# A reordered slot, joint norm factors and a new start in a gated cross-attention kernel

### What does this kernel compute?

```python
def _layernorm(x): return (x - mean(x)) / sqrt(var(x) + 1e-5)
# x (64, 256, 256), ctx (64, 77, 256), mask (64, 256, 77)
q = einsum('bsd,od->bso', _layernorm(x), W) + b
logits = einsum('bqd,bkd->bqk', q, ctx) + (1.0 - mask) * -1e9
attn = einsum('bqk,bkd->bqd', softmax(logits), ctx)
x = x + tanh(g_xattn[0]) * attn
x = x + tanh(g_ffn[0]) * einsum('bsi,oi->bso', _layernorm(x), sign(w_ffn))
```

### What was edited?

TensorE's slot is reordered: transposes of x of row t+1 first (they came just before the feed-forward product), then the transposes of the probabilities, logits with the transposes of x1, values, projection, feed-forward. In the feed-forward product both high parts come before both low parts, and only the low ones wait for VectorE. ScalarE takes the feed-forward scale first, then the copy of the probabilities, the copy of x_t, the high part, exp, m and the scaling of x. VectorE takes y, both moments, the reciprocal, logits, keys, low part, x1. The factor tanh(g) is applied in ScalarE's copy of the probabilities, so the product c1 on VectorE is gone. GpSimd adds eps and takes the power for two norms at once (128x4 in place of two of 128x2), after y and neg_mask. Slots 0 and 1 are written out as a start of their own, with x_t copied in halves by two engines, an early Exp on ScalarE, half of the sum of W there, and a later load of w_ffn.

```diff
 # GpSimd
+            def add_eps(i, kinds):
+                pool.tensor_tensor(ve[:, i, kinds], st[:, i, kinds, :, 2], eps[:, kinds], ALU.add).then_inc(ve_done, 1)
+            def power(i, kinds, k):
+                pool.wait_ge(ve_done, k)
+                pool.tensor_tensor(rstd[:, i, kinds], ve[:, i, kinds], minus_half[:, kinds],
+                                   ALU.pow).then_inc(rstd_done, 1)
             def slot(t0, r):
-                if exists(t0, r + 3):
-                    add_eps(st1, ve1, (r + 3) % R, t + 4, stats1_done, ve1_done)
-                    power(ve1, rstd1, (r + 3) % R, t + 4, ve1_done, rstd1_done)
-                    shift((r + 3) % R, t + 4)
+                if exists(t0, r + 1):
+                    pool.wait_ge(mask_loaded[(r + 1) % N // 2], landed(t0, r + 1))
+                    at_least(pool, logits_done, t)
                 if exists(t0, r - 3):
                     pool.tensor_tensor(y[:, i, T - 1], ffn_scaled[:, (r - 3) % 2], x1[:, i, T - 1],
                                        ALU.add).then_inc(y_last_done, 1)
-                if exists(t0, r - 2):
-                    add_eps(st2, ve2, i, t - 1, stats2_done, ve2_done)
-                    power(ve2, rstd2, i, t - 1, ve2_done, rstd2_done)
 ...
                 if exists(t0, r + 1):
                     negmask(r + 1)
+                if exists(t0, r + 3):
+                    pool.wait_ge(stats1_done, t + 4)
+                if exists(t0, r - 2):
+                    pool.wait_ge(stats2_done, t - 1)
+                if kinds.start < kinds.stop:
+                    add_eps(r % R, kinds)
+                    power(r % R, kinds, t + 4)
+                    pool.wait_ge(rstd_done, t + 4)
+                if exists(t0, r + 3):
+                    shift(r + 3, t + 4)
+                if exists(t0, r - 2):
+                    pool.tensor_tensor(c2[:, (r - 2) % R], rstd[:, r % R, 1], gate_ffn[:],
+                                       ALU.mult).then_inc(c2_done, 1)
 # ScalarE
             def slot(t0, r):
-                if exists(t0, r - 1):
-                    act.activation(p_t[:, (r - 1) % 2], pt_ps[0:K, 0:S], ACT.Copy).then_inc(pt_done, 1)
 ...
                 if exists(t0, r - 3):
                     act.activation(ffn_scaled[:, (r - 3) % 2], ffn_ps[T - 1][:, 0:D], ACT.Copy,
                                    scale=c2[:, (r - 3) % R, T - 1:T]).then_inc(ffn_scaled_done, 1)
+                if exists(t0, r - 1):
+                    transposed_p(t0, r - 1)
 ...
+                if exists(t0, r + 1):
+                    transposed_x(t0, r + 1)
                 if exists(t0, r - 2):
                     act.activation(x1_hi[:, r % 2], x1t_ps[:], ACT.Copy).then_inc(hi_done, 1)
                 if exists(t0, r):
+                    exps(t0, r)
 ...
-                if exists(t0, r + 1):
-                    transposed_x(t0, r + 1)
                 if exists(t0, r + 3):
+                    scale_rows(t0, r + 3)
+            pipeline(act, slot, 2)
 # VectorE: y; stats2, stats1; reciprocal; logits; keys; x1_lo; x1
-                    dve.tensor_tensor(c1[:, i], recip[:, i], gate_attn[:], ALU.mult).then_inc(c1_done, 1)
 # TensorE
             def slot(t0, r):
                 t = t0 + r
+                late = isinstance(t, int) and t == 2
+                if exists(t0, r + 1) and not late:
+                    transpose_x(t0, r + 1)
                 if exists(t0, r - 1):
+                    transpose_p(t0, r - 1)
 ...
-                if exists(t0, r + 1):
-                    transpose_x(t0, r + 1)
                 if exists(t0, r - 2):
-                    pe.wait_ge(lo_done, t - 1)
+                    pe.wait_ge(hi_done, t - 1)
 ...
-                    for j in range(T):
-                        for n, part in enumerate((x1_hi, x1_lo)):
+                    for n, part in enumerate((x1_hi, x1_lo)):
+                        if n == 1:
+                            pe.wait_ge(lo_done, t - 1)
+                        for j in range(T):
 # TensorE, the start in place of slots 0 and 1
+            m_step(0, 0, 2, 1)
+            m_step(1, 0, 2, 2, pt_ps)
+            transpose_halves(0)
+            warm_up(4)
+            logits(0)
+            transpose_halves(1)
+            warm_up(2)
+            pair_keys(0, 2)
+            warm_up(2)
+            logits(1)
+            transpose_p(0, 0)
+            m_step(0, 1, 4, 3)
+            transpose_x(0, 2)
+            values(0, 0)
+            m_step(1, 1, 4, 4)
 ...
+            pipeline(pe, slot, 2)
```

More of the change, by code:

```diff
@@ L198, in squares, with norm1_at, norm2_at @@
         def squares(t0, n):
-            return not isinstance(t0, int) or 4 <= t0 + n < NB - 2
+            return not isinstance(t0, int) or 6 <= t0 + n < NB - 2
         def sq_landed(t0, n):
-            return t0 * (G * DMA // 4) + G * DMA * (n // 4)
+            return t0 * (G * DMA // 4) + G * DMA * (n // 4 - (n % 4 == 0))
+        def norm1_at(n):
+            return (n - 3) % R
+        def norm2_at(n):
+            return (n + 2) % R
         def moves(t0, n):
@@ L222, in flamingo_block, with pipeline @@
         MOVE_END = NB - 4
-        def pipeline(eng, slot, after={}):
-            for t in range(FIRST):
+        def pipeline(eng, slot, begin=0):
+            for t in range(begin, FIRST):
                 slot(t - t % N, t % N)
-                if t in after:
-                    after[t]()
             with eng.Fori(FIRST // N, LAST // N) as group:
@@ L279, in move_xs @@
                 i = n % 2
-                sp.wait_ge(xs_done, T * (t0 + n + 1))
+                sp.wait_ge(xs0_done, t0 + n + 1)
+                sp.wait_ge(xs1_done, t0 + n + 1)
                 sp.dma_start(xs_r[:, i].bitcast(F32), xs[:, n % R]).then_inc(xs_moved[i], DMA)
+            load_x(0, 0)
+            load_ctx(0, 0)
+            load_x(0, 1)
+            load_x(0, 2)
+            load_mask(0, 0)
+            load_ctx(0, 2)
+            load_x(0, 3)
+            load_mask(0, 2)
+            load_x(0, 4)
             def slot(t0, r):
@@ L333, in negmask @@
                                    ALU.mult).then_inc(negmask_done, 1)
[L335 to L340, removed]
             def norm1(n):
-                add_eps(st1, ve1, n, n + 1, stats1_done, ve1_done)
-                power(ve1, rstd1, n, n + 1, ve1_done, rstd1_done)
+                pool.wait_ge(stats1_done, n + 1)
+                add_eps(norm1_at(n), slice(0, 1))
+                power(norm1_at(n), slice(0, 1), n + 1)
+                pool.wait_ge(rstd_done, n + 1)
                 shift(n, n + 1)
@@ L385, in _, with scale_rows @@
+                if exists(t0, r - 2):
+                    pool.tensor_tensor(c2[:, (r - 2) % R], rstd[:, r % R, 1], gate_ffn[:],
+                                       ALU.mult).then_inc(c2_done, 1)
+                if isinstance(t, int) and t == 1:
+                    pool.wait_ge(gate_ready, 2)
+            pipeline(pool, slot)
         @block.scalar
         def _(act):
[L387 to L395, removed]
+            def scale_rows(t0, n):
+                act.wait_ge(shift1_done, t0 + n + 1)
+                act.wait_ge(x_loaded[n % N], landed(t0, n))
+                at_least(act, xt_psum, t0 + n - 3)
+                for j, done in enumerate((xs0_done, xs1_done)):
+                    act.activation(xs[:, n % R, j], x_in[:, n % N, j], ACT.Identity,
+                                   scale=rstd[:, norm1_at(n), 0, j:j + 1],
+                                   bias=shift1[:, n % R, j:j + 1]).then_inc(done, 1)
@@ L417, in _ @@
+            act.activation(wq_copy[:], wq_raw[:, 1], ACT.Copy,
+                           accum_out=row_sum[:, 1:2]).then_inc(wq_sum_done, 1)
+            act.dma_start(wf_raw[:], w_ffn.rearrange("(c p) i -> p c i", c=C)).then_inc(wf_loaded, DMA)
             keys_step(0, 1)
             m_step(0, 0, 1)
[L420 to L425, removed]
+            m_step(1, 0, 2, pt_ps)
@@ new lines, in _, with exps @@
+            transposed_half(0)
+            def exps(t0, n):
+                act.wait_ge(logits_done, t0 + n + 1)
+                at_least(act, pt_psum, t0 + n - 1)
+                for j in range(T):
+                    ins = act.activation(prob[:, n % 2, j], neg_l[:, n % 2, j], ACT.Exp, scale=-1.0,
+                                         bias=neg_max[:, n % R, j:j + 1],
+                                         accum_out=prob_sum[:, n % R, j:j + 1])
+                ins.then_inc(exp_done, 1)
@@ L427, in transposed_x, with transposed_p @@
+            def transposed_p(t0, n):
+                act.wait_ge(pt_psum, t0 + n + 1)
+                at_least(act, pv_psum, t0 + n - 1)
+                act.activation(p_t[:, n % 2], pt_ps[0:K, 0:S], ACT.Copy,
+                               scale=g_tanh[0:K, 0:1]).then_inc(pt_done, 1)
             def transposed_x(t0, n):
@@ L431, in transposed_x @@
                 act.activation(x_t[:, n % 2], xt_ps[:], ACT.Copy).then_inc(xt_done, 1)
```

(233 more changed lines are left out.)

172 lines of the change are left out of this document (71 added, 101 removed).

### Where does the old version spend its time?

How to read it: one execution, slowest core, us unless ns; L and a number is a source line. 1 busy time by engine, 2 the same in 40 slices (tenths; PEclk the granted TensorE clock), 3 DMA queues, 4 the chain that set the end, 5 groups by cost and what they waited for, 6 DMA issues and landing times.

```text
span 285.5 us, 9372 instructions
## 1 busy us (share of the span) xinstructions
PE 273.0 (96%) x2222; PEld 262.9 (92%) x2222; DVE 247.8 (87%) x815; ACT 244.6 (86%) x709; POOL 214.2 (75%) x585
## 2 busy tenths in 40 slices
PE   6779999999999999999999999999999999999982
PEld 5768999999999999999999999999999999999961
DVE  3477999999999999999999999999999999998882
ACT  1488999999999999999999999999999999999642
POOL 2456788878887888888878888888888878886543
PEclk9799999999999999999999999999999999999999
DMA  6905669697879778888788887887787878851212
GB/s 188 296 3 177 218 228 288 221 283 227 276 222 284 260 253 253 247 257 260 236 243 268 254 253 243 246 258 252 246 263 252 255 241 265 258 173 73 77 69 78
DMA packets 61762, 63.83 MB, mean 224 GB/s; under 512 B 24688, under 2 KB 38064, under 8 KB 61744
## 3 DMA queue, kind: packets, MB, share of 16 engines
q1 hardware_dynamic: 60896, 63.10, 70.8%
q10 hardware_dynamic: 848, 0.53, 0.6%
HBM read 32.15 MB, written 16.78 MB: 171 GB/s over the span
## 4 chain that ended last, share of the span: by engine, by line
PE 90%; ACT 3%; DMA 2%; issue 1%; POOL 1%; DVE 1%; POOLq 0%; SPq 0%; ACTq 0%
PE ffn_ps L747 22%; PE pv_ps L729 19%; PE l_ps L710 16%; PE ctx_ps L633 12%; PE x1t_ps L716 9%; PE xt_ps L669 6%; PE pt_ps L693 5%; DMA ctx_v<-in_ctx_dram 2%; ACT xs L393 1%; PE xt_ps L672 1%; PE ctx_ps L623 1%; POOL y L367 1%; POOL rstd L329 0%; ACT L400 0%; DVE x_lo L588 0%
## 5 line engine op out<-in xcount | busy, mean ns | idle before, releaser
L329 POOL TENSOR_TENSOR rstd<-ve,minus_half 128x2 f32<-128x2 f32 x128 | 89.0, 695 | 10.0
L710 PE MATMUL l_ps<-m_sb,x_t 128*128 128x77 f32 x512 | 77.7, 255 | 0.8 <-ACT m_sb L406 0.5
L710 PEld LDWEIGHTS l_ps<-m_sb,x_t 128*128 128x128 f32 x512 | 74.6, 191 | 1.5 <-ACT x_t L431 0.8
L716 PE MATMUL x1t_ps<-ident,x 128*128 128x128 f32 x256 | 68.9, 273 | 0.0
L393 ACT ACTIVATE xs<-x_in,shift,rstd 128x256 f32<-128x256 f32 x126 | 68.1, 590 | 0.0
L729 PE MATMUL pv_ps<-ctx_v,p_t 77*128 77x256 f32 x256 | 66.2, 381 | 1.0 <-ACT p_t L448 1.0
L747 PE MATMUL ffn_ps<-wf_t,x_hi 128*128 128x256 f32 x256 | 55.7, 299 | 2.5 <-DVE x_lo L588 2.4
L596 DVE SCALAR_TENSOR_TENSOR x<-pv_ps,c,x_in 128x256 f32<-128x256 f32 x128 | 55.5, 475 | 1.3 <-PE pv_ps L729 1.3
L588 DVE TENSOR_TENSOR x_lo<-x1t_ps,x_hi 128x512 fp32r<-128x512 f32 x64 | 44.2, 691 | 13.9 <-ACT x_hi L462 11.0
L367 POOL TENSOR_TENSOR y<-ffn_scaled,x 128x256 f32<-128x256 f32 x64 | 46.5, 726 | 9.4 <-ACT ffn_scaled L455 9.2
L747 PE MATMUL ffn_ps<-wf_t,x_lo 128*128 128x256 f32 x256 | 50.9, 280 | 0.0
(11 more groups left out here) (53 smaller groups left out, 425.1 us busy)
## 6 DMA issues: line engine op xcount, KB each, us to landing
x_in<-in_x_dram SPq DMA_DIRECT2D x64, 256.0 KB, 2.9
out_dram<-y SPq DMA_DIRECT2D x64, 256.0 KB, 2.3
xs_r<-xs SPq DMA_DIRECT2D x56, 256.0 KB, 2.3
ctx_v<-in_ctx_dram SPq DMA_DIRECT2D x32, 154.0 KB
mask_in<-in_mask_BxSxS_ik_dram SPq DMA_DIRECT2D x32, 154.0 KB, 3.4
ctx_sq<-in_ctx_dram SPq DMA_DIRECT2D x116, 40.0 KB, 2.3
wq_raw<-in_L_xattn_W_dram ACTq DMA_DIRECT2D x1, 256.0 KB, 4.1
wf_raw<-in_L_ffn_weight_dram ACTq DMA_DIRECT2D x1, 256.0 KB, 5.3
```

The costliest lines, as they stand in the source:

```text
L329: pool.tensor_tensor(res[:, i], ve[:, i], minus_half[:], ALU.pow).then_inc(res_done, 1)
L710: ins = pe.matmul(l_ps[:, j * K:(j + 1) * K], x_t[:, r % 2, c, j * P:(j + 1) * P], m_sb[:, c, r % R], start=(c == 0), stop=(c == C - 1))
L716: ins = pe.transpose(x1t_ps[:, c, j * P:(j + 1) * P], x1[:, (r - 2) % R, j, c * P:(c + 1) * P], ident[:])
```

### What were the times without the change?

| what | value |
|---|---|
| time, median of 3 (range) | 287.2 us (286.2 to 287.6) |
| the profiled execution: its own time; its span | 287.27 us; 285.5 us |
| busy: PE, VectorE, ScalarE, GpSimd | 273.0, 247.8, 244.6, 214.2 us |
| mean granted clock of TensorE | 0.992 |
| chain that ended last, share of PE | 90% |
| GpSimd in one slot: y, neg_mask, ve, mr, shift, c2 | 0.73, 0.33, 0.19, 0.19, 0.19, 0.19 us |
| DMA xs_r<-xs, issue to landing, min / median / max | 2.3 / 2.3 / 4.1 us |

### Faster or slower?

The edit cost 14.0% of the run time.

The changed kernel takes 326.4 us (324.5 to 328.2, 10 runs) against 286.2 us of the kernel before in the same comparison: ratio 1.140, 95% interval 1.136 to 1.144. It is 40.2 us slower, and far outside the predicted range.

A forecast was written before the change was run, and what follows sets the result against it. The prediction took TensorE to bound the steady stretch, leaving gains only at the start: 287.2 us less 4.5 for the start plus 1.5 for a new loop gives 284.2 us, range 279.5 to 292.5.

The forecast's parts named there:

- TensorE bounds the steady stretch: Steady stretch: TensorE, busy 40.00 of 40 us with unchanged work per slot, is the limit, so reordering brings nothing there.
- a new loop: ScalarE and GpSimd, feed-forward scale round to the next: 4.1 us, costing 0.02 to 0.03 us per slot, 1.5 us in all.
- The strongest way to the other side: GpSimd's power on 128x4: if its other 0.5 us doubles, loop 4.6 us, kernel near 312 us; a quarter gives 290 us.
- The written-out start: Start of the kernel, 14 us for some 9 us of TensorE work: better overlap was to save 4.5 us.
- The copy of xs has less time: Transposes at the head of TensorE's slot leave this copy, landing 2.3 us after issue, less time; taken as nothing.

### Why was the prediction wrong?

The main cause of the 40.2 us is a loop between ScalarE and GpSimd, which sets the slot at 4.76 us on average where TensorE alone needs 4.07 us; 0.69 us in some 58 slots are the 40 us. ScalarE's feed-forward scale releases GpSimd's y; behind it in GpSimd's order come neg_mask, the addition of eps, the power, mr and shift; shift releases ScalarE's scaling of x, which is ahead of the next feed-forward scale. With y and neg_mask moved behind the norm work, and not one instruction less, the kernel took 297.9 us in place of 326.4 us.

- **TensorE bounds the steady stretch, its work stays the same, so the new order can win nothing there.** Right of the kernel before, where TensorE was busy 40.00 of 40 us. In the changed kernel the loop took over as the bound, and TensorE was busy 73.17 of 80 us.
- **There is a new loop, as long as TensorE's slot (4.1 us), for 1.5 us in all.** This is the step that failed. The mechanism was right, its size was not: the forecast had 3.86 us of work and 0.25 us of hand-overs, and 49 rounds in the trace of the changed kernel take 4.76 us on average. Of the difference 0.33 us are the power, 1.02 us on 128x4 against 0.69 us on 128x2, which the forecast named as its rival and left out of its sum. Another 0.32 us are hand-overs: between the eight steps lie 0.57 us on average and not 0.25 us. From the feed-forward scale to y it was 0.19 us on average, between two steps on GpSimd 0.08 us on average, five times per round, and from shift to the scaling of x mostly 0.03 us; the next feed-forward scale overlaps the end of the scaling of x by 0.09 us. Where a loop and the bound are equal, each 0.1 us in its estimate is 6 us in the time. The trace of before had the gaps of 0.08 us between dependent steps on GpSimd, and they were not read off.
- **The strongest way to the other side: a wider power costs more; with 0.5 us more the kernel ends near 312 us.** The direction came true, by 0.33 us and not by 0.5 us. But it was not enough alone: with the power taken on two columns only, and the second norm's power left out, the kernel still took 308.9 us, 22 us above before. The two prices are also a little low by the forecast's own terms: 0.5 us more in 60 slots is 30 us and gives 314 us, a quarter of it 292 us, where it had 312 and 290 us.
- **The loop is what matters, not which engine the idle time is put down to.** This was no step of the prediction, but the test of it. In the changed kernel TensorE's only large wait, 23.9 us, was for the copy of the probabilities. The Trainium skill, "Perfetto Trace Analysis", section Optimization Strategy, advises to find the gaps on the most contended engine and the semaphore behind them, and to make that dependency start sooner. Here that gap alone misleads: with the copy put ahead of the feed-forward scale, the kernel took 345.6 us. It had lengthened the loop by 0.36 us (slot 5.13 us). The releaser has to be followed back until an instruction repeats. Moving neg_mask alone out of the loop, a step that no gap on TensorE names, gave 300.4 us.
- **The written-out start saves 4.5 us.** Too much. The first values product came 4.3 us earlier, but then TensorE waited 2.50 us for the centred signs of the feed-forward weights, and slot 3's logits began only 0.55 us earlier. The forecast had counted some 9 us of TensorE work in the 14 us after the first logits. In the trace of before TensorE is busy for 12.32 of these 14.22 us, so that 1.9 us were idle. The start was judged by TensorE's work, and VectorE's chain there was not followed.
- **The copy of xs has less time, which is nothing here.** True as long as the loop gives it time: no wait of the changed kernel's TensorE is for it. Without the loop it is not true. With y and neg_mask behind the norm work and the keys' transpose late on VectorE, TensorE waited 6.3 us in 10 slots for this copy, out of 6.5 us idle in the steady stretch. The forecast took the copy at its median of 2.3 us; single copies took up to 4.5 us there.

What stays open: 8.5 us of the kernel without the loop and with the keys' transpose late (294.9 us, against 286.4 us before). 6.3 us of it are seen as waits for the copy of xs, but the run that gave the copy its time back, with TensorE's transposes of x and ScalarE's copy of x_t in their old places, took 304.0 us, by its trace in a second loop of 4.33 us. So the cause of this part is read from the trace and not shown by a run. The keys' transpose ahead of the low part of x1 on VectorE cost 3.0 us (297.9 to 294.9 us). The rest of about 2 us was not looked into.

### What carries over to other kernels?

When a change reorders in-order engines, write down each round trip that comes back to the same instruction one slot later, and add its start-to-start distances from a trace, not its durations: a loop of engines that are busy 57% and 75% of the time bound this kernel as hard as a full one would. Keep the work that another engine waits for ahead of the work that itself waits for that engine (here, the factors for the next rows ahead of y). A move can be right with one order of the other engines and wrong with another. With p_t behind the feed-forward scale, going back with the transposes and the copy of x_t alone cost 9 us; that the old place of p_t would have saved them is argued from the trace and was not run.

### What did the runs show of the hardware?

- GpSimd's power took 0.70 us on 128x2 and 1.02 us on 128x4, while the addition took 0.19 and 0.20 us. Two powers in one instruction thus save 0.38 us of GpSimd's time per slot, but lengthen by 0.32 us the way of whoever needs only the first.
- In 49 rounds of the changed kernel GpSimd's y started 0.12 to 0.25 us after the end of the feed-forward scale on ScalarE, once 0.52 us (0.19 us on average). ScalarE's scaling of x started 0.03 or 0.04 us after the end of shift on GpSimd in 38 rounds and 0.16 to 0.18 us in 11. Between steps on GpSimd where one needs the other's result it was 0.07 to 0.09 us.
